# One chain of peaks and delays for both batches, gate scores out of the output projection, and the experts' first layer in three fp16 products

**Trace summary.** The page is one execution under the profiler, slowest core; times in us unless marked ns, Lnnn a source line. Parts: engine busy times, 40 slices in busy tenths (PEclk is TensorE's granted clock), DMA queues, the critical chain, the costliest instruction groups (busy, mean ns, idle before and its releaser), DMA issues.

```text
span 448.9 us, 7288 instructions
## 1 busy us (share of the span) xinstructions
PE 376.0 (84%) x2526; PEld 274.4 (61%) x2526; DVE 263.6 (59%) x661; ACT 181.5 (40%) x381; POOL 159.2 (35%) x145
## 2 busy tenths in 40 slices
PE   0899998999799799798979867815999999999805
PEld 0646765566456565455525834614999999999604
DVE  3558664479984369966999768584222222222265
ACT  1324565435443335231321252421655666666303
POOL 3204354325232212105410411105466666665400
PEclk9999999999999999996999659855999999999958
DMA  8910000000000057000009142021222222222197
GB/s 243 391 47 1 1 1 1 1 0 2 1 1 1 1 143 233 0 1 1 0 4 324 50 140 95 0 94 60 71 95 94 96 95 95 89 89 72 58 294 280
DMA packets 23349, 36.68 MB, mean 82 GB/s; under 512 B 7345, under 2 KB 16433, under 8 KB 22929
## 3 DMA queue, kind: packets, MB, share of 16 engines
q1 hardware_dynamic: 17184, 23.76, 15.6%
q0 software_dynamic: 3952, 10.37, 7.6%
q10 hardware_dynamic: 2176, 2.10, 1.4%
HBM read 26.91 MB, written 9.31 MB: 81 GB/s over the span
## 4 chain that ended last, share of the span: by engine, by line
PE 55%; DVE 23%; issue 8%; DMA 5%; POOL 4%; ACT 2%; SPq 2%; DVEq 0%; POOLq 0%; ACTq 0%
PE ps L1273 18%; PE ps L1521 12%; PE ps L1533 11%; PE ps L1376 5%; DMA cols<-in_L_conv_bv_dram 2%; POOL tiles L496 2%; PE ps L1501 2%; PE ps L1491 2%; DVE top_of L836 2%; DMA tiles<-expert_rows_dram 2%; PE ps L1655 1%; PE ps L1480 1%; POOL l L490 1%; DVE work L875 1%; DVE u_h L849 1%
## 5 line engine op out<-in xcount | busy, mean ns | idle before, releaser
L1521 PE MATMUL ps<-late 128*128 128x128 f32 x468 | 78.4, 281 | 0.0
L1521 PEld LDWEIGHTS ps<-late 128*128 128x128 f32 x468 | 74.9, 197 | 5.7
L496 POOL TENSOR_TENSOR tiles<-tiles 128x512 f16<-128x512 f32 x32 | 38.3, 1218 | 87.0 <-ACT tiles L669 87.0
L1533 PE MATMUL ps<-l,late 128*128 x234 | 69.1, 381 | 0.0
L1152 DVE TENSOR_TENSOR late<-ps,qk 128x256 f32<-128x256 f32 x39 | 16.5, 424 | 79.5 <-PE ps L1533 79.5
L727 ACT ACTIVATE late<-ps,b_sb 128x128 f32<-128x128 f32 x117 | 34.4, 365 | 46.8 <-PE ps L1521 46.8
L1376 PE MATMUL ps<-u_h,tiles 128*128 128x256 f16 x256 | 46.2, 279 | 6.4 <-DVE u_l L850 6.4
L544 POOL DMA_INDIRECT expert_rows_dram<-late,idx x39 | 38.4, 985 | 32.0 <-DVE late L1152 32.0
L540 POOL DMA_INDIRECT late<-token_rows_dram,idx x39 | 37.9, 971 | 29.6 <-DVE idx L1114 18.1
L1273 PE MATMUL ps<-l 128*128 128x512 f16 x192 | 44.2, 380 | 0.7 <-DVE l L753 0.7
L719 ACT ACTIVATE late<-l 128x768 f32 x39 | 32.8, 843 | 13.4 <-issue 13.4
(11 more groups left out here) (305 smaller groups left out, 695.2 us busy)
## 6 DMA issues: line engine op xcount, KB each, us to landing
l<-in_L_ffn_W_dram SPq DMA_DIRECT2D x16, 384.0 KB, 5.7
l<-in_x_dram SPq DMA_DIRECT2D x4, 512.0 KB, 8.4
token_rows_dram<-val SPq DMA_DIRECT2D x2, 1024.0 KB, 4.0
tiles<-expert_rows_dram SPq DMA_DIRECT2D x8, 256.0 KB, 4.9
work<-expert_rows_dram SPq DMA_DIRECT2D x8, 256.0 KB, 7.6
l<-in_inv_f_dram SPq DMA_DIRECT2D x1, 1536.0 KB, 6.8
out_dram<-l SPq DMA_DIRECT2D x3, 512.0 KB, 2.9
qk<-in_L_ffn_b_dram SPq DMA_DIRECT2D x8, 128.0 KB, 5.2
```

Of the source, the lines that this page charges most:

```text
L496: PL.tensor_tensor(Pt[1][:, n % 2, s], prob[:, n % 2, s], Pt[0][:, n % 2, s], ALU.subtract).then_inc(p_low, 1)
L1521: last = PE.matmul(psh[s % 2][:, m * P:(m + 1) * P], w1_now[s % 2][:, k * H + m * P:k * H + (m + 1) * P], xT[:, s % 2, k * P:(k + 1) * P], ...
L1533: last = PE.matmul(psy[s % 2], hf[:, s % 3, m * P:(m + 1) * P], weight_out(s, m), start=(m == 0), stop=(m == HC - 1))
```

**Starting point.**

| | us |
|---|---|
| median of 3 runs (449.87 to 451.2) | 450.31 |
| the profiled execution | 450.71 |
| its span, the time that the trace covers | 448.9 |
| PE busy | 376.0 (84%) |
| DVE busy | 263.6 (59%) |
| ACT busy | 181.5 (40%) |
| POOL busy | 159.2 (35%) |

**Task.**

```
Q, K, V = proj(LN(t))                               # 8 heads of 32 channels
corr  = irfft(rfft(Q) * conj(rfft(K))).mean(channels of a head)
w, delays = top_k(corr, k = int(2*ln(1024)) = 13)   # one list for each batch and head
w     = softmax(w)
ctx[l] = sum_k w[k] * V[(l - delays[k]) mod N]
t     = t + ctx @ Wo.T + bo
x = LN(t);  scores = x @ Wg + bg                    # 8 experts
vals, idx = top_k(scores, 2);  gates = softmax(vals)
out = sum over both of gate * (gelu(x @ W1[idx] + b1) @ W2[idx] + b2)     # W1 is 256x384, W2 384x256
t = t + out
```

**Patch.**

1. **One chain for both batches.** The spectra of both batches lie side by side, 16 rows (`BH`) instead of 8, so `correlate`, `delays`, `weight_spectrum` and `w_fold` run once. In the order of PE both projections come first, then all tokens' transposes, then the chain, then both inverses and both output projections.
2. **Gate scores are linear in the tokens,** so the gate matmuls now run on the tokens before attention is added, and the attention's part of the scores comes from eight more columns of the output projection's weights (Wo times Wg, computed in stage 1 by `gate_means` and `gate_columns`). `add_attention` adds tokens and scores together, 264 columns.
3. **The inverse and the output projection take fp32 operands** instead of three fp16 products; the splits of Y and `cx` on ACT, DVE and POOL are gone. The delays are applied by DVE alone, in four pieces.
4. **The experts' first layer takes three fp16 products:** 18 matmuls instead of 6 for a tile, with the weight address in a register. The weights are split once for each expert, ahead of time (`first_high` on ACT, `first_low` on DVE, 128x768 each, eight of both). ACT's copy of the weights for each tile is gone; ACT makes the high half of the gathered rows, DVE the low half.
5. **`keep_busy`:** matmuls of 512 columns whose results nobody reads, at six places where PE waits: 6, 8, 20, 14, 24 and 16 of them.

```diff
+            def keep_busy(dst, n):
+                for _ in range(n):
+                    PE.matmul(dst, qkvW[0][:, 0, 0:P], qkvW[0][:, 0, 0:512], start=True, stop=True)
...
             def inverse(b):
-                pe.wait_ge(inv_in, 32)
-                pe.wait_ge(y_low, 2 * b + 2)
                 for m in range(CC):
                     dst = fill(f"I{b}")
+                    if m == 0:
+                        keep_busy(dst, 0 if b else 20)
+                    pe.wait_ge(y_ready[b], 1)
                     for which in range(2):
-                        last = product(dst[:, which * QUARTER:(which + 1) * QUARTER],
-                                       [(hl(Y, S, 4 + 2 * which + k, cs_), tuple(even(t, which, k) for t in inv)) for k in range(2)])
+                        for k in range(2):
+                            last = PE.matmul(dst[:, which * QUARTER:(which + 1) * QUARTER], Y32[b][:, 4 + 2 * which + k, m * P:(m + 1) * P],
+                                             even(inv32, which, k), start=(k == 0), stop=(k == 1))
...
             def out_project(b):
...
+                    dst = fill(f"O{b}")[:, 0:C + E]
+                    for k in range(CC):
+                        PE.matmul(dst, cx32[b][:, k, j * P:(j + 1) * P], woW[:, k, :], start=(k == 0), stop=False)
+                    for i, row in enumerate(bo16):
+                        last = PE.matmul(dst, ones[:, :], row, start=False, stop=(i == 1))
...
             def hidden(s):
                 pe.wait_ge(x_taken, s + 1)
-                pe.wait_ge(w1_copied, s + 1)
                 if s >= 2:
                     pe.wait_ge(gelu_done, s - 1)
                 for m in range(HC):
-                    for k in range(CC):
-                        last = PE.matmul(psh[s % 2][:, m * P:(m + 1) * P], w1_now[s % 2][:, k * H + m * P:k * H + (m + 1) * P], xT[:, s % 2, k * P:(k + 1) * P],
-                                         start=(k == 0), stop=(k == CC - 1))
+                    for n, (l, r, k) in enumerate([(l, r, k) for k in range(CC) for l, r in ((0, 0), (0, 1), (1, 0))]):
+                        last = PE.matmul(psh[s % 2][:, m * P:(m + 1) * P], weight_in(s, l, k, m), xT[:, s % 2, r, k * P:(k + 1) * P],
+                                         start=(n == 0), stop=(n == 3 * CC - 1))
...
@@ main program of PE
             project(0)
             spectra(1, 0)
             spectra(1, 1)
-            correlate(0)
-            project(1, range(SPLIT))
...
-            weight_spectrum(0)
-            project(1, range(SPLIT, NT))
+            project(1)
+            for b in range(B):
+                for k in range(4):
+                    turn_tokens(b, k)
+            correlate()
+            for b in range(B):
+                for half in range(2):
+                    gate(b, half)
+            weight_spectrum()
             inverse(0)
-            correlate(1)
+            inverse(1)
             out_project(0)
-            weight_spectrum(1)
...
+            out_project(1)
@@ ACT, for each tile
-                    ACTV(w1_now[i % 2], experts[:, bass.ds(expert, 1), 0:CC * H].rearrange("p a c -> p (a c)"), ACT.Identity).then_inc(w1_copied, 1)
+                    act.wait_ge(x_turned, i + 1)
+                    ACTV(xT[:, i % 2, 0, :], psx[i % 2], ACT.Identity).then_inc(x_high_made, 1)
@@ DVE, for each tile
-                V.tensor_copy(xT[:, s % 2, :], psx[s % 2]).then_inc(x_taken, 1)
+                dve.wait_ge(x_high_made, s + 1)
+                V.tensor_tensor(xT[:, s % 2, 1, :], psx[s % 2], xT[:, s % 2, 0, :], ALU.subtract).then_inc(x_taken, 1)
```

More of the change, by code:

```diff
@@ L206, in conv_attn_moe_kernel @@
         fold = [view(l0, 16, [4, C], F32), view(tiles, 0, [4, C], F32)]
[L207 to L209 removed]
+        prod = [[view(r, 4 * i, [4, C], F32) for i in range(2)] for r in (late, work)]
@@ L227, in conv_attn_moe_kernel @@
-        cx = [view(late, 16 + 4 * i, [CC, N], F16) for i in range(2)]
+        cs = sb("cs", [P, 10, 4 * HEADS])
+        spec = sb("spec", [P, 2, 4 * BH])
+        dspace = [view(tiles, 4 * i, [N], F32) for i in range(4)]
+        even32 = view(work, 0, [4, QUARTER], F32)
+        top = sb("top", [BH, 24])
+        wT = [sb(f"wT_{i}", [P, NT * BH], F16) for i in "hl"]
+        by_sum = sb("by_sum", [BH, BH])
+        w32 = cs[:, :, :].rearrange("p a b -> p (a b)")
+        wh = bp_all[:, :].rearrange("p (n x) -> p n x", n=4)
@@ L338, in conv_attn_moe_kernel @@
         RESULT_LAG = 3
-        tT = [view(l0, 0, [CC, N], F32), view(work, 8, [CC, N], F32)]
+        tT = [view(late, 8 * b, [CC, N], F32) for b in range(B)]
         sc, mx = (small_a[:, k * P:(k + 1) * P].rearrange("p (j e) -> p j e", e=E) for k in range(2))
@@ L938, in delays @@
                 wait_taken(dve, fe)
+                for e in range(5, 7):
+                    first_low(e)
                 full(fo)
@@ new lines, in inverse_even @@
+            def inverse_even(b):
+                for m in range(CC):
+                    f = fills(f"I{b}")[m]
+                    full(f)
+                    step(V.tensor_copy(ehalf[b][:, m, 0:QUARTER], bank(f)[:, QUARTER:512]))
+                    e0 = ehalf[b][:, m, 0:QUARTER]
+                    V.tensor_tensor(ehalf[b][:, m, QUARTER:HALF], e0, bank(f)[:, 0:QUARTER], ALU.add)
+                    V.tensor_tensor(ehalf[b][:, m, HALF:HALF + QUARTER], e0, bank(f)[:, 0:QUARTER], ALU.subtract).then_inc(v_taken, 1)
+                wait_taken(dve, f)
@@ L1493, in gate, with gate_means, gate_columns @@
                 last.then_inc(filled, 1)
+            def gate_means():
+                pe.wait_ge(consts_made, 2)
+                pe.wait_ge(wg_in, 32)
+                dst = fill("wgm")
+                for k in range(CC):
+                    last = PE.matmul(dst[:, 0:E], mean_of_all[:, :], wg_sb[:, k, :], start=(k == 0), stop=(k == CC - 1))
+                last.then_inc(filled, 1)
+            def gate_columns():
+                wait_taken(pe, FIRST["wgm"])
+                dst = fill("woWg")
+                for m in range(CC):
+                    for o in range(CC):
+                        PE.matmul(dst[:, m * E:(m + 1) * E], raw(7, o)[:, m * P:(m + 1) * P], wg_sb[:, o, :], start=(o == 0), stop=(o == CC - 1))
+                for o in range(CC):
+                    last = PE.matmul(dst[0:1, CC * E:(CC + 1) * E], bo_col[:, o:o + 1], wg_sb[:, o, :], start=(o == 0), stop=(o == CC - 1))
+                last.then_inc(filled, 1)
             def turn_gathered(s):
@@ L1615, in _ @@
             dst = fill("perm")
+            keep_busy(dst, 24)
             for q in range(2 * TT):
```

533 lines of the change are left out of this document (266 added, 267 removed).

**After the run.** Faster: a run takes 2.5% less time than it did.

| | before | changed |
|---|---|---|
| median, us | 450.75 (449.87 to 451.54, 4 runs) | 439.19 (438.2 to 441.6, 4 runs) |
| span of the profiled execution, us | 448.9 | 436.4 |

The ratio is 0.9752, 95% interval 0.9705 to 0.9798: some 11 us faster, on the forecast's side and 2.7 us above its 436.5. Run again beside e9 and e10 (run e11), the changed kernel gave 439.22 against 449.95, ratio 0.9737 (0.968 to 0.9795).

The account below looks back on a forecast made before the run. PE was taken to bound the experts' loop alone, PE and DVE in turn the middle, DVE the routing. Net -2.4 (middle with stage 1), +0.3, -2 and -9.7 sum to -13.8: 436.5 us, range 427 to 450.

Parts of the forecast that it names:

- Stage 1: First part, to 159.4 us: 12 added fp32 records of 8 columns, partly in PE's idle time, +0.5 us, bounds 0 and +1.5.
- The middle: Projection's start to the route's start: one chain for both batches, route starts at 290.2 instead of 293.04, -2.9 us.
- The routing: DVE's chain with 24 keep_busy ahead of the permutation: +0.3 us, bounds -1.2 (permutation at full clock) and +3.
- The loop's start: Start of the experts' loop: 16 keep_busy bring the clock's rise forward, -2 us, bounds 0 and -3.3.
- The steady tiles: Experts' loop: 36 steady tiles at 2.58 us instead of 2.85, -9.7 us.
- A: Middle: the clock holds full from 204 on, Y and not PE ends last, 7 us less: 429.5; chance 0.15.
- B: Experts' loop: weight load not hidden at 128 columns, 0.081 a matmul, tile 3.0: 451.4 us; chance 0.12.
- C: Experts' loop: handoff over ACT and DVE or longer POOL requests make a tile 2.75: 442.6 us; chance 0.18.
- D: Experts' loop: register-addressed weight loads make every first-layer matmul take 0.110, tile 3.52: 470 us; chance 0.07.

Follow-up runs that it names:

- e9: Changed kernel with batch 1's gates behind W, result matmuls in a row, bias added once by DVE, 12 keep_busy in stage 1: 427.21 us, ratio 0.948.
- e10: Changed kernel with only 12 more keep_busy in stage 1, ahead of the last sum of values: 439.77 us, ratio 0.9737.
- e11: Changed kernel again, unchanged, on the same chip as the two others of its group: 439.22 us, ratio 0.9737.
- e1: Changed kernel with the experts' first layer as before, six fp32 matmuls a tile from ACT's copy of the weights: 446.65 us, ratio 0.9875.
- e7: Changed kernel without the two one-row bias matmuls in each output projection block, bias left out: 432.06 us, ratio 0.9545.
- e2: Changed kernel without its 88 keep_busy matmuls: 443.79 us, ratio 0.9809.
- e4: Changed kernel with a 256-column fp16 matmul instead of a 128-column one before each result matmul, whose place in the group moved: 441.21 us, ratio 0.9758.
- e5: Changed kernel with a tile's three result matmuls in a row: 436.85 us, ratio 0.9672.
- e6: Changed kernel without the product of the weights' low half, twelve first-layer fp16 matmuls a tile instead of eighteen: 429.28 us, ratio 0.9519.
- e3: Changed kernel with batch 1's gates behind W and the fillers moved (14 before T, 8 before W, 6 before the inverse): 438.1 us, ratio 0.9664.
- e8: Changed kernel with batch 1's gates behind W and the three result matmuls in a row: 432.64 us, ratio 0.9573.

**Why the prediction was right.**

Span against span, 12.5 us were gained where 13.8 were forecast. By the steps of the forecast:

- **Stage 1**, +0.5 forecast, -0.9 measured. The last sum of values ran at full clock, 2.8 us, and in the profiled execution of before at half, 4.46. That is luck of an execution and not the change; without it the additions are +0.8, and the span's gain would be 10.8.
- **The middle**, -2.9 from the projection's start to the route's, measured -2.9 (133.6 to 130.7). The steps agree too: gates 10 us for 64 records with the fall inside, 9.99 measured; T and the 8 `keep_busy` at half clock, 3.4 each, 3.52; W's end 234, measured 233.3. Sizes were off and cancelled. The clock rose before the 20 `keep_busy`, which took 4.5 and not 6.9, so the inverse began at 238.6, 2.4 earlier than forecast, 0.9 of it stage 1's. This is luck again: in e11, the same kernel, W ran at half clock to its end and the 20 took 5.98, and in e1 and e7 6.3; there they and not Y are what the inverse waits for. On the other side the inverses took 0.4 more than forecast, and the sixteen output blocks 22.4 and not 21.2, 1.42 a block and not 1.32.
- **The routing**, +0.3, measured +0.3 (16.1 to 16.5). The bound of -1.2, for a permutation at full clock, was wrong: it took 2.79 at a granted clock of 0.93, and 2.63 in e1, where the clock was full, 0.16 less than the 2.79 of before at half clock.
- **The loop's start**, -2, measured -2.1: first to last transposes went from 106.9 to 98.7, and 38 x 0.16 of these 8.2 are the steady tiles' part. e1 gives nearly the same split by itself (2.0 and 6.2), and in e2 2.2 go back without the filler.
- **The steady tiles**, -9.7 forecast, -6.1 measured. This is the mis-sized term: a tile takes 2.70 and not 2.58. The 0.056 for an fp16 matmul and the 0.22 for transposes were right; I took over the result layer's passes at the length that they had behind fp32 matmuls of 0.110, and behind one of 0.056 the first pass of each pair is longer, 3 x 0.056 = 0.17 a tile: my sum for PE, 2.53, and 0.17 are the 2.70. e4 and e5 show that it is what stands before that decides, and the rows of the loads in e4 that the weight load is what shows. POOL's 2.56, which I had set beside PE, was no bound here; e6 shows that it would not have been one at 2.35 either.
- **The tail**, not in the forecast, -0.8.

Of the rivals, A (the clock holds) is wrong by the rows of the gates. B is wrong at fp16: loads and matmuls of 128 columns follow each other at 0.056, not 0.081. The Trainium skill (TensorE: Matmul & The Clock Gate, Back-to-back issue gap) has 81 ns for such a stream and its formula for a single matmul 56; this trace, with 18 register-addressed weights a tile, agrees with the second. But B's idea, a load that a short matmul does not cover, holds for the three fp32 loads of a tile. C is wrong (the first layer's matmuls wait for DVE 0.4 us in the whole loop), and D too: the register-addressed loads cost nothing to be seen. Two slips in D changed nothing: its border is (2.96 - 1.54) / 18 = 0.079 a matmul and not 0.093, and its evidence against did not bear on it, since before's register held the address of the result's moving operand and not of a weight load. e1 puts part 4's share at 6.2 us by the traces; the rest of the gain is the middle, the filler before the loop and the tail.

**What to carry to other kernels.**

When a matmul is made shorter, look at the weight load of the next one: what hid behind 0.11 us may show behind 0.056, and putting the few long loads in a row pays once instead of three times. Before calling an engine's rate the next bound, ask how far its work runs ahead and for how many rounds. The two one-row matmuls that add a bias cost here 0.53 of a block's 1.42, with 0.2 of it in the fp32 passes behind them; DVE could add the same once, mostly where it waited.

**What the runs showed of the hardware.**

- The clock fell and rose at different places in executions of the same instructions: 32 gate records behind W took 5.96 us in e3 and 3.57 in e8; the last sum of stage 1, 2.8 or 4.4; the 20 `keep_busy` 4.5 in one execution of the changed kernel and 5.98 in the other. A single execution is some 2 us longer or shorter for each such place.
- Full clock was lost within the 64 gate records, fp32 matmuls of 8 columns with PE busy without a gap: they took 9.2 to 11.6 us in the nine executions that have them in a row, where 64 x 0.110 is 7.0. It came back behind or within the matmuls of 512 columns: in the changed kernel the 8 ahead of W ran at half clock, W's end and the 20 behind it at full; in e11 it rose only within the 20; in e2, without them, W (2.08) and a part of the first inverse (5.38 instead of 3.45) ran at half.
- An fp32 pass of 256 columns took 0.27 behind an fp16 matmul of 128 columns and 0.216 behind one of 256 or behind another fp32 pass (the changed kernel, e4, e5).
- The 32 matmuls of the permutation, 39 columns each, hardly depend on the clock: 2.79 to 2.81 us at half (before, e2), 2.63 at full (e1, the row below). The 24 `keep_busy` ahead of them could give no more than that difference.

```profile
299.72 2.63 PE ps L1683 x32
```
